# The last batch's mixer and feed-forward block in two pairs of chunks

## What was changed

The last batch's mixer, second layernorm and second feed-forward block run for two pairs of chunks, `PARTS = (chunks 0 and 1, chunks 2 and 3)`. The helpers get a parameter `chunks` and work on those columns alone: a matmul of the up, gated and hidden layers has 256 columns and there are twice as many; the layernorms, residuals, silus, gelus, gatings and results run on half the tokens, twice. The counts of the pairs go on as if the second were batch `B` (`s + 1`). `SP_tail` gives the order of each engine. On TensorE the first pair's mixer goes inside the steps 2 and 3, the first pair's feed-forward block follows the last step, and the second pair's mixer is cut into its slots 4, 6 and 9, its transposes and first gated blocks into slots 16 to 18; the second pair's slots end the kernel. The mixer uses the banks 5 and 6 (first pair) or 7 and 6 (second) for up, and 7 for down. Loops before the last batch are issued as before.

The diff, cut to its core (the other helpers get `chunks` in the way of `moments`, `gating` and `half_layer`; `span(chunks)` is the slice of chunks, `tokens(chunks)` that of tokens):

```diff
 FFN_SLOTS = 5 * KB
+PARTS = (range(0, NC // 2), range(NC // 2, NC))
 JOIN_SLOTS = [6, 9, 12, 16]
...
+        def M_bank(n, o):
+            return (5, 6)[o // 2] if n == B - 1 else (7, 6)[o // 2]
...
-            def store(b):
-                sp.wait_ge(F["f2"]["res"], b + 1)
-                sp.dma_start(rows_of(d["out"], b), x2[:, :, :]).then_inc(st_out, 16)
+            def store(b, chunks=WHOLE, n=None):
+                sp.wait_ge(F["f2"]["res"], (b if n is None else n) + 1)
+                sp.dma_start(rows_of(d["out"], b)[:, span(chunks), :], x2[:, span(chunks), :]).then_inc(st_out, 16)
...
-            P(B - 1), back(B - 1), scaled_rows(B - 1), store(B - 2), store(B - 1)
-            sp.wait_ge(st_out, B * 16)
+            P(B - 1), back(B - 1), scaled_rows(B - 1), store(B - 2)
+            for a in range(2):
+                store(B - 1, PARTS[a], B - 1 + a)
+            sp.wait_ge(st_out, B * 16 + 16)
...
-            def M_residual(b):
-                pool.wait_ge(s_xa, b * NC + NC)
+            def M_residual(b, n, chunks=WHOLE):
+                k = span(chunks)
+                pool.wait_ge(s_xa, b * NC + chunks[-1] + 1)
                 pool.wait_ge(x1_moved, b + 1)
-                pool.tensor_tensor(x1m[:, :, :], xa[:, :, :], x1m[:, :, :], ALU.add).then_inc(m_xab, 1)
-
-            def M_bias(b):
-                pool.wait_ge(m_xab, b + 1)
-                pool.tensor_tensor(x1m[:, :, :], x1m[:, :, :],
-                                   b2row[:, :].unsqueeze(1).to_broadcast([128, NC, D]), ALU.add).then_inc(m_xab2, 1)
+                pool.tensor_tensor(x1m[:, k, :], xa[:, k, :], x1m[:, k, :], ALU.add).then_inc(m_xab, 1)
+
+            def M_bias(n, chunks=WHOLE):
+                k = span(chunks)
+                pool.wait_ge(m_xab, n + 1)
+                pool.tensor_tensor(x1m[:, k, :], x1m[:, k, :],
+                                   b2row[:, :].unsqueeze(1).to_broadcast([128, len(chunks), D]), ALU.add).then_inc(m_xab2, 1)
 
...
-                M_residual(s)
+                if p is None:
+                    for a in range(2):
+                        M_residual(s, s + a, PARTS[a]), M_bias(s + a, PARTS[a])
+                    return
+                M_residual(s, s)
...
-            def moments(s, b, x, eps=EPS_LN):
-
-                for c in range(NC):
+            def moments(s, b, x, eps=EPS_LN, chunks=WHOLE):
+
+                k = span(chunks)
+                for c in chunks:
                     last = dve.bn_stats(s.st[:, c, :], x[:, c, :])
                 last.then_inc(s.stats, 1)
...
+            def LN_M_moments(b, n, chunks=WHOLE):
+                dve.wait_ge(s_xa, b * NC + chunks[-1] + 1)
+                moments(ln_m, n, xa, EPS_LN, chunks)
+
+            def LN_M_inverse(n, chunks=WHOLE):
+                inverse(ln_m, n, chunks)
+
+            def LN_M_rows(n, chunks=WHOLE):
+                dve.wait_ge(m_xab, n + 1)
+                normed(ln_m, n, xa, xa, chunks)
...
+            def gating(n, b, o, chunks=WHOLE):
+
+                f, k = F[n], tokens(chunks)
                 dve.wait_ge(f["gate"], b * 2 * KB + 2 * o + 2)
                 dve.wait_ge(f["silu"], b * KB + o + 1)
-                dve.scalar_tensor_tensor(out=gated(n, b)[:, o, :], in0=bank[gate_bank(n, b, o) + 1][:, :], scalar=s2[:, o:o + 1],
-                                         in1=gate_out(n, b, o), op0=ALU.mult, op1=ALU.mult).then_inc(f["hid"], 1)
-
...
+            def M_result(b, n, chunks=WHOLE):
+                k = span(chunks)
+                dve.wait_ge(m_xab2, n + 1)
                 if b > 0:
                     dve.wait_ge(st_out, b * 16)
-                dve.wait_ge(m_down, b + 1)
-                dve.tensor_tensor(x2[:, :, :], heads(bank[6]), x1m[:, :, :], ALU.add).then_inc(m_x2, 1)
+                dve.wait_ge(m_down, n + 1)
+                bk = 6 if len(chunks) == NC else 7
+                dve.tensor_tensor(x2[:, k, :], heads(bank[bk])[:, k, :], x1m[:, k, :], ALU.add).then_inc(m_x2, 1)
...
+            def SP_tail(s):
+
+                first, second = PARTS
+                SP_first(s, None), SP_step(s, None, 1)
+                rhs(s, 2, 0), rhs(s, 2, 1)
+                LN_M_moments(s, s, first), LN_M_inverse(s, first), LN_M_rows(s, first)
+                new_state(s, 2, 0), new_state(s, 2, 1), attended(s, 2)
+                rhs(s, 3, 0), rhs(s, 3, 1)
+                M_result(s, s, first), LN_F2(s, first), attended(s, 3)
+                LN_M_moments(s, s + 1, second), gating("f2", s, 0, first)
+                LN_M_inverse(s + 1, second), gating("f2", s, 1, first)
+                LN_M_rows(s + 1, second), gating("f2", s, 2, first), gating("f2", s, 3, first)
+                M_result(s, s + 1, second), LN_F2(s + 1, second)
+                gating("f2", s + 1, 0, second), gating("f2", s + 1, 1, second)
+                result("f2", s, x2, first)
+                gating("f2", s + 1, 2, second), gating("f2", s + 1, 3, second)
+                result("f2", s + 1, x2, second)
 
             def F1_end(f1):
...
-            SP(B - 1, None, None)
-            for o in range(KB):
-                gating("f2", B - 1, o)
-            result("f2", B - 1, x2)
+            SP_tail(B - 1)
...
+            def M_input_part(n, chunks):
+                k = tokens(chunks)
+                act.wait_ge(m_tr, n + 1)
+                act.activation(xT[:, k], bank[4 + 2 * (n % 2 == 0)][:, k], ACT.Identity, scale=ln2w, bias=ln2b).then_inc(m_xT, 1)
+
+            def M_gelus_part(n, chunks):
+
+                for o in range(KB):
+                    act.wait_ge(m_up, n * KB + 2 * (o // 2) + 2)
+                    src = bank[M_bank(n, o)][:, 256 * (o % 2):256 * (o % 2) + 256]
+                    act.activation(hid[1][:, o, tokens(chunks)], src, ACT.Gelu, bias=b1[:, o:o + 1]).then_inc(m_gelu, 1)
+
+            def SP_tail(s):
+
+                first, second = PARTS
+                SP_first(s, None), SP_step(s, None, 1, None)
+                solved(s, 2, 0), solved(s, 2, 1), M_input_part(s, first)
+                output_T(s, 2, 0), output_T(s, 2, 1), M_gelus_part(s, first)
+                solved(s, 3, 0), solved(s, 3, 1), output_T(s, 3, 0), output_T(s, 3, 1)
+                input_T("f2", s, first), silus_F("f2", s, ALL, first)
+                gelus2("f2", s, 0, first), M_input_part(s + 1, second), gelus2("f2", s, 1, first), M_gelus_part(s + 1, second)
+                gelus3("f2", s, 0, first), gelus3("f2", s, 1, first)
+                input_T("f2", s + 1, second), silus_F("f2", s + 1, ALL, second)
+                gelus2("f2", s + 1, 0, second), gelus2("f2", s + 1, 1, second)
+                gelus3("f2", s + 1, 0, second), gelus3("f2", s + 1, 1, second)
...
-            def half_layer(w, src, k, pair, bk, done):
-
+            def half_layer(w, src, k, pair, bk, done, chunks=WHOLE):
+
+                t = tokens(chunks)
                 for i in range(2):
                     o = 2 * pair + i
-                    last = pe.matmul(bank[bk + i][:, :], w[:, k, 128 * o:128 * o + 128], src[:, k, :],
+                    last = pe.matmul(bank[bk + i][:, t], w[:, k, 128 * o:128 * o + 128], src[:, k, t],
                                      start=(k == 0), stop=(k == KB - 1))
...
+            def M_T_part(n, chunks):
+
+                pe.wait_ge(ln_m.rows, n + 1)
+                if n == B:
+                    pe.wait_ge(m_gelu, n * KB)
+                transposes(xa, m_tr, 4 + 2 * (n % 2 == 0), chunks)
+
+            def M_up_part(n, chunks):
+
+                pe.wait_ge(m_xT, n + 1)
+                if n == B:
+                    pe.wait_ge(m_x2, n)
+                for o in range(KB):
+                    pe.matmul(bank[M_bank(n, o)][:, 256 * (o % 2):256 * (o % 2) + 256], wm1[:, 128 * o:128 * o + 128],
+                              xT[:, tokens(chunks)], start=True, stop=True).then_inc(m_up, 1)
+
+            def M_down_part(n, chunks):
+
+                for k in range(KB):
+                    pe.wait_ge(m_gelu, n * KB + max(k + 1, 2))
+                    for c in chunks:
+                        last = pe.matmul(bank[7][:, 128 * c:128 * c + 128], hid[1][:, k, 128 * c:128 * c + 128], wm2[:, k, :],
+                                         start=(k == 0 and c == chunks[0]), stop=(k == KB - 1), skip_group_check=True)
+                last.then_inc(m_down, 1)
+
+            def SP_tail(s):
+
+                first, second = PARTS
+                SP_first(s, None), SP_step(s, None, 1, None)
+                state_keys(s, 2, 0), state_keys(s, 2, 1)
+                pe.wait_ge(j_act, s * NA + NA)
+                pe.wait_ge(j_dve, s * ND + ND)
+                solve(s, 2, 0), solve(s, 2, 1), state_queries(s, 2, 0), state_queries(s, 2, 1)
+                update(s, 2, 0), update(s, 2, 1), M_T_part(s, first)
+                output(s, 2, 0), output(s, 2, 1), M_up_part(s, first), attend(s, 2)
+                state_keys(s, 3, 0), state_keys(s, 3, 1), M_down_part(s, first)
```

(45 more changed lines are left out.)

117 lines of the change are left out of this document (51 added, 66 removed).

## What the kernel has to compute

```python
x = x + 0.5 * ffn(layernorm(x))          # same weights in both feed-forward blocks
x = x + attn(layernorm(x))
x = x + 0.5 * ffn(layernorm(x))

def ffn(x):                              # hidden size 512, scales s1, s2, sh1, sh2, s3
    h = silu(x @ w1 * s1) * (x @ w2 * s2)
    h = gelu(h @ h1 * sh1)
    h = gelu(h @ h2 * sh2)
    return h @ w3 * s3

def attn(x):
    n = layernorm(x) * ln1_w + ln1_b
    q, k, v = l2norm(silu(n @ Wq)), l2norm(silu(n @ Wk)), silu(n @ Wv)
    o = gdn_recurrence(q, k, v, sigmoid(n @ Wa), sigmoid(n @ Wb))   # delta rule, 8 heads of 128
    x = x + o @ Wo
    h = layernorm(x) * ln2_w + ln2_b
    return x + (gelu(h @ W1 + b1) @ W2 + b2)
```

## The kernel as it stood

| | us |
|---|---|
| median of 3 runs | 1455.09 |
| lowest and highest | 1453.94, 1455.58 |
| profiled execution, device time | 1452.58 |
| its span in the profile | 1450.9 |
| TensorE busy | 1386.9 (96%) |
| VectorE busy | 832.8 (57%) |
| ScalarE busy | 666.4 (46%) |
| GpSimd busy | 565.0 (39%) |

### Its profile

The page is one execution under the profiler, slowest core; times in us unless marked ns, Lnnn a source line. Parts: engine busy times, 40 slices in busy tenths (PEclk is TensorE's granted clock), DMA queues, the critical chain, the costliest instruction groups (busy, mean ns, idle before and its releaser), DMA issues.

```text
span 1450.9 us, 24752 instructions
## 1 busy us (share of the span) xinstructions
PE 1386.9 (96%) x9600; PEld 943.4 (65%) x9600; DVE 832.8 (57%) x2440; ACT 666.4 (46%) x1122; POOL 565.0 (39%) x641
## 2 busy tenths in 40 slices
PE   7998999999999999999999999999999999889968
PEld 3455776567866578566865678665885668656934
DVE  3467487564864467744775648645677437652330
ACT  2467466225662366425662256623664256622222
POOL 0038043841448134560438414481345604383000
PEclk9999799999999999999999999999999999889979
DMA  5130244731554235731446315542357314453000
GB/s 178 42 105 15 57 106 99 131 85 48 138 102 103 52 84 124 131 88 37 108 99 131 85 45 134 107 103 56 84 125 138 76 35 107 106 80 85 8 1 8
DMA packets 359542, 124.97 MB, mean 86 GB/s; under 512 B 325280, under 2 KB 340352, under 8 KB 359424
## 3 DMA queue, kind: packets, MB, share of 16 engines
q1 hardware_dynamic: 359424, 123.38, 37.3%
HBM read 79.58 MB, written 43.76 MB: 85 GB/s over the span
## 4 chain that ended last, share of the span: by engine, by line
PE 81%; DVE 7%; issue 5%; POOL 3%; ACT 2%; DMA 1%; SPq 0%; DVEq 0%; POOLq 0%; ACTq 0%
PE bank L1283 26%; PE bank L1389 9%; PE bank L1312 5%; PE bank L1446 4%; PE bank L1291 4%; PE bank L1473 4%; PE bank L1482 4%; PE bank L1414 3%; PE bank L1429 3%; PE bank L1463 3%; PE bank L1454 3%; PE bank L1437 3%; PE bank L1667 2%; PE bank L1676 2%; POOL blkT L542 1%
## 5 line engine op out<-in xcount | busy, mean ns | idle before, releaser
L1283 PE MATMUL bank<-big,h 128*128 128x512 f32 x992 | 443.6, 595 | 0.0
L1283 PEld LDWEIGHTS bank<-big,h 128*128 128x128 f32 x992 | 182.7, 190 | 202.8 <-issue 200.4
L496 POOL TENSOR_TENSOR rnorm<-ssq,mhalf 128x16 f32<-128x16 f32 (+1 forms) x35 | 84.1, 2403 | 487.5 <-DVE ssq L757 487.5
L1389 PE MATMUL bank<-wqkv,nT 128*128 128x512 f32 x336 | 162.0, 601 | 0.0
L542 POOL TENSOR_TENSOR blkT<-blkT,blkP 128x31 f32<-128x31 f32 (+15 forms) x248 | 135.2, 545 | 19.4
L539 POOL TENSOR_TENSOR blkP<-blkA,blkT 128x31 f32<-128x31 f32 (+15 forms) x248 | 130.2, 525 | 31.3 <-DMA blkA<-blocks_out 12.5
L1312 PE MATMUL bank<-xT,w 128*128 128x512 f32 x256 | 119.7, 613 | 8.8 <-DVE big L658 4.6
L1048 ACT ACTIVATE big<-bank,cols 128x512 f32<-128x512 f32 x64 | 43.0, 687 | 138.4 <-PE bank L1283 100.5
L1055 ACT ACTIVATE big<-bank,cols 128x512 f32<-128x512 f32 x64 | 43.1, 686 | 125.6 <-PE bank L1283 125.6
L871 DVE TENSOR_TENSOR MT<-bank,MT 128x512 f32<-128x512 f32 x56 | 38.6, 691 | 103.9 <-PE bank L1429 103.9
L1312 PEld LDWEIGHTS bank<-xT,w 128*128 128x128 f32 x256 | 47.6, 196 | 65.1 <-issue 48.5
(11 more groups left out here) (216 smaller groups left out, 2447.9 us busy)
## 6 DMA issues: line engine op xcount, KB each, us to landing
rows_or_g<-g_rows SPq DMA_DIRECT2D x28, 512.0 KB, 5.1
q_rows<-mid SPq DMA_DIRECT2D x28, 512.0 KB, 5.0
QET<-q_rows SPq DMA_DIRECT2D x112, 128.0 KB, 4.3
k_rows<-R SPq DMA_DIRECT2D x27, 512.0 KB, 2.7
KT<-k_rows SPq DMA_DIRECT2D x108, 128.0 KB, 3.7
sgf<-e_rows SPq DMA_DIRECT2D x21, 512.0 KB, 4.9
blocks_out<-R SPq DMA_DIRECT2D x128, 32.0 KB, 1.7
blkA<-blocks_out SPq DMA_DIRECT2D x8, 512.0 KB, 3.9
```

What stands on the lines that cost most here:

```text
L496: pool.tensor_tensor(rnorm[:, heads_of], ssq[:, heads_of], mhalf[:, :].to_broadcast([128, heads_of.stop - heads_of.start]), ALU.pow).then_ ...
L1283: last = pe.matmul(bank[bk + i][:, :], w[:, k, 128 * o:128 * o + 128], src[:, k, :], start=(k == 0), stop=(k == KB - 1))
L1389: pe.matmul(bank[4 + n % 2][:, :], nT[:, 128 * c:128 * c + 128], wqkv[:, i // 2, 512 * (i % 2):512 * (i % 2) + 512], start=True, stop=True ...
```

## On the chip

The kernel now needs 1.3% less time.

| | before | after |
|---|---|---|
| median, us | 1454.88 (1453.94 to 1455.58) | 1435.34 (1435.10 to 1439.87) |
| profiled execution, device time | 1452.58 | 1435.15 |
| its span | 1450.9 | 1433.4 |
| TensorE busy | 1386.9 (96%) | 1381.1 (96%) |
| VectorE, ScalarE, GpSimd busy | 832.8, 666.4, 565.0 | 838.0, 671.9, 564.4 |

Four runs of each on one chip: the ratio after to before is 0.9873, with a 95% interval of 0.9853 to 0.9894. That is 1.3% or 19.5 us faster. The forecast was 1437.9 (1434.0 to 1443.7), faster by 17.2.

The account below looks back on a forecast made before the run. Behind the recurrence TensorE lost 14.47 us to idle waits and 6.3 to a low clock. Step by step the span fell 17.2 us (cross-check: 22.0 removed, 5.15 added, net 16.9), giving 1437.9, range 1434.0 to 1443.7.

Parts of the forecast that it names:

- (a): First pair's mixer layernorm on VectorE: runs from 1361.6 to 1365.7, so TensorE's transposes at 1366.21 don't wait.
- (b): Steps 2 and 3: first pair's mixer matmuls cover the right-hand side's 0.72 us; last attend starts at 1380.75.
- (c): First pair's second layernorm runs under step 3, in time; the gated layer starts at 1383.5.
- (d): First pair's gated layer: TensorE waits 0.5 us for gating 0 and 1.8 for gating 1, behind the inverse.
- (e): First pair's slots 0 to 15: downs wait 0.95 us for gelus; second pair's layernorm hidden with 1.4 to spare.
- (f): Slot 16 to the last down matmul: TensorE waits 0.7 us for the copy; matmuls end at 1429.8.
- The time of an instruction at 256 columns: TensorE's new matmul size: 0.2175 us each, a fixed 6 ns included; bounds 0.2145 and 0.2235.
- (g): Last result, half the size: ends at 1430.9; 2.78 us from there to the span's end, bounds 2.3 and 2.8.
- Rival 1: New tail: the clock falls once or twice, 1.7 us each, gain 15.5 to 13.8, median 1439.6 to 1441.3; chance 0.22.
- Rival 2: New tail: the chain becomes the bound, longer layernorm and doubled waits, gain 12.5, median 1442.6; chance 0.10.
- Rivals 3 and 4: Small matmuls keep TensorE below 2.4 GHz, 25 us slower; a shared count holds the first pair back, no change; 0.03 each.

Follow-up runs that it names:

- e4: The changed kernel with gating 1 of the first pair ahead of the inverse of the second pair's layernorm on VectorE; 1432.30 us, ratio 0.9845.
- e1: The kernel before, with unused 128x512 matmuls keeping TensorE busy while it waits for the two layernorms; 1449.36 us, ratio 0.9964.
- e3: The changed kernel with the first pair's mixer inside steps 2 and 3, but the feed-forward block whole behind the second pair's mixer, and one store; 1449.85 us, ratio 0.9972.
- e8: e6 with an unused one-column silu ahead of the first pair's copy, so ScalarE loads its silu table earlier; 1433.73 us, ratio 0.9858.
- e6: e4 with the second pair's down matmuls one slot later (ahead of slot 10 instead of 9); 1434.39 us, ratio 0.9865.
- e5: The changed kernel with three unused 128x512 additions on VectorE ahead of gating 1, lengthening TensorE's wait; 1440.44 us, ratio 0.9907.
- e9: The changed kernel as it is, run again on another chip; 1435.18 us, ratio 0.9878.
- e2: The changed kernel with both pairs' mixers behind the last attend, none inside the steps or slots, feed-forward block still in pairs; 1448.33 us, ratio 0.9954.

## Review

### Why the prediction was right, point by point

The change's trace starts its tail 1.15 us late, which is taken off here.

- **(a), (b) held.** Layernorm's end 1365.7, forecast 1365.7; the transposes at 1366.2 don't wait. The right-hand side's wait is gone (downs 1374.66, solve 1376.45, 1.79 apart). Last attend 1380.66, forecast 1380.75.
- **(c) held.** Gated layer at 1383.4, forecast 1383.5.
- **(d) held.** The idle columns show 0.39 and 1.32. From start to start, less 0.2158 an instruction, the waits cost 0.65 and 1.6, forecast 0.5 and 1.8; the slots start at 1389.17, forecast 1389.3. e4 shows the inverse as the cause.
- **(e), (f) mis-sized.** The wait for the gelus costs 0.6 from start to start, forecast 0.95; that for the copy 0.33, forecast 0.7. The copy's two gelus, costed as still ahead of it, are nearly through when its transposes end: it starts 0.2 us behind them. A gelu takes 0.47 and the copy 0.38, both forecast at 0.5.
- **The time of an instruction at 256 columns was off.** 64 instructions take 13.81 us (1414.46 to 1428.27), 0.2158 each, forecast 0.2175. Two of them are 2.3 ns longer than one of 512 (27.47 / 64 = 0.4292 in before); the line through 128 columns gave 6 ns, since an instruction of 128 doesn't lie on the line of the other two. The Trainium skill's 2.5 ns a matmul ("TensorE: Matmul & The Clock Gate", section Back-to-back issue gap; its formula is for an isolated one) was nearer, and the trace agrees with it at this size.
- **(g) mis-sized.** Result's end 1430.0, forecast 1430.9, the sum of what is above. From there to the end of the span 2.26, forecast 2.78 with 2.3 as its bound. The last store has half the bytes: SyncE waits 1.9 us for it to land in before, e1 and e3, where it is whole, and 1.4 or 1.5 in the nine traces where it is half.

In sum, against the forecast the slots start 0.1 us early, the second downs 0.5, the second pair's slots 0.8, and the result ends 0.9 early; with 0.5 at the store the tail is 1.4 us shorter than the sum. GpSimd's 0.72 an operation (forecast 0.63) is off the path. The profiled execution still takes 1435.15, next to the forecast's 1435.4, because its tail also begins 1.15 us later: that the two agree to 0.25 us is partly luck. Nothing ties the 1.15 us to the change: in e8, with the same instructions ahead of the tail, it begins at 1358.92, and in e6 at 1360.88. The rest of the distance between 1435.34 and 1437.9 is that before's median is 2.3 us above its profiled execution, and the change's only 0.2.

- **Rival 1** (a clock fall) has its mechanism and its price from e5, but in the change the clock is 1.00 in every stretch, in the first trace and in e9's. The change's slowest run lies 4.8 us above its fastest (9.4 in e9); whether a fall in the tail is part of that, no trace tells.
- **Rival 2** (longer chains) isn't there: the first pair's rows end 0.5 us before their transposes (1366.87, 1367.36), and the second pair's second layernorm has 1.1 us to spare (rows end at 1407.43, transposes at 1408.56).
- **Rivals 3 and 4** are out: 256 columns hold 2.4 GHz, and no count holds one pair for the other; the first pair's store is issued at 1413.8.

### What to carry to other kernels

At the end of a program, where no other batch covers a latency chain, split the last batch so that one part's chain of small operations lies under the other part's matmuls, at every stage: half of the split gave only 3.80 (e3) or 6.57 (e2) of the 18.13 us here, since the 18 small operations take as long for half the data. In a queue that serves both parts, put first what feeds TensorE's next instruction, and load a function table under the stage before (worth 0.32 us here). To compare versions whose difference lies in one stage, measure that stage in the traces from a common point.
